# Folding the cross-attention's query and output weights into keys and values, and routing masks turned by transposes

## The chip, the core and the metric

The kernel runs on one core of one Trainium2 chip, as one program in which the order of the instructions on every engine is written out by hand and every wait is a semaphore. The metric is the device time of one launch in microseconds (us), the median of several runs; lower is better.

## The reference

One pre-norm decoder layer on x of 4 x 512 x 128 (batch, tokens, channels), in three residual steps. All arithmetic is float32. Cut to what the change touches:

```python
x = x + attn(layernorm(x))           # 16 heads of 64, causal, with a pruning mask made from head 0
x = x + xattn(layernorm(x), ctx)     # 4 heads of 32, 32 context rows of 96 channels per batch
x = x + ffn(layernorm(x))            # 8 experts, each token goes to the one with the highest logit

def xattn(q, kv, Wq, Wk, Wv, Wo, bo):
    qp, kp, vp = q @ Wq.T, kv @ Wk.T, kv @ Wv.T
    qh, kh, vh = (split_heads(t) for t in (qp, kp, vp))
    attn = softmax(einsum('bhqd,bhkd->bhqk', qh, kh) * 32 ** -0.5)
    ctx = merge_heads(einsum('bhqk,bhkd->bhqd', attn, vh))
    return ctx @ Wo.T + bo
```

## The kernel before

**Stages.** The front (about the first 80 us) normalises x, computes head 0's scores of all batches, sums them into F_all and prunes the first batch on VectorE (DVE: max and match_replace rounds). Then come 32 pairs of heads, 8 pairs for each of the four batches. In a pair, TensorE (PE) transposes the probabilities of the pair (L850), computes the next pair's scores (L815), projects queries and keys of a later pair (L789 to L791), spreads the inverse row sums (L880), and forms the values (L827) and the output projection (L837). DVE adds the bias to each score tile (L1273) and scales the values (L1286), ScalarE (ACT) does the exponentials (L625) and copies transposed probabilities out of PSUM (L630), GpSimd (POOL) splits queries and keys into a high and a low part and repeats the inverses (L396). After pair 32 the feed-forward stages of the four batches follow, `feed_forward` of PE, DVE and `side` and `gelus` of ACT; each runs 8 experts x 4 blocks x 3 matmuls (L1120 to L1122) on inputs that DVE multiplies by the routing mask (L1394, L1395), then Gelu on ACT (L728) and the down projection (L1134).

**Cross-attention** of a batch is a chain of small steps that is threaded through other work. For batch 0 it runs in the last 8 pairs: step n of `side_step(n)` belongs to head n of the last batch. n = 3 turns the normalised rows (`ln1`), n = 4 multiplies them by the query weights (`xq`, L1038 here), n = 5 computes scores against `kblk`, a block-diagonal arrangement of the four heads' keys (`xscore`, L984), n = 7 turns the probabilities (`xprobs`), n = 8 multiplies by the block-diagonal values (`context`, L996), n = 9 multiplies by the output weights (`xout`, L1002), n = 11 and 12 make the router's logits, n = 14 turns the routing picks into `maskT16` (`mask`, L1019: four matmuls of `pick3`, 24 columns, with the identity). After steps 3, 4, 7, 8, 11 and others DVE copies the PSUM bank out (L1424) and sets `side_read`, for which PE's transposes of the next pair wait. For batches 1 to 3 the same steps are threaded through the feed-forward stage of the batch before: `xq` at its start (L980), `xscore` after `experts_start`, and `STEP_AT` puts `xprobs` after expert block 7, `context` after 9, `xout` after 11, `ln2` after 21, `logits` after 23, and `mask` after the last. There ACT copies the banks out (L547), `xq`'s and `context`'s too, and PE waits for the copied query (`xq_read`) before `experts_start`.

**Keys and values** are made in the front: PE multiplies ctxT by the key weights into bank 6 and a four-fold copy of it (`ctx4`, made by DVE, L1217) by the value weights into bank 5; ACT copies the diagonal blocks into `kblk` (L657) and `vblk_all` (L663), and POOL copies one batch at a time into `vblk` (L463). PE waits for these copies before `scores(0, 1)` and `scores(0, 2)`.

**Loops.** On PE, DVE, ACT and POOL the feed-forward stages of batches 1 and 2 are one loop body (`Fori(1, B - 1)`); those of batches 0 and 3 are written out.

A float32 matmul stands in the trace as two instructions (a 512-column one as x2, four of 128 columns as x8), a transpose as one, and a matmul of split operands (fp32r) as one for each of its three products.

Of the kernel before, what the change touches and what calls it, by code (L numbers as in the profile page):

```python
# [22 lines left out]
P = 128  # L23
# [32 lines left out]
def program(nc, a, out):  # L56
    with ExitStack() as ctx:  # L57
# [91 lines left out]
        ctx4 = VP[1][0:CD, 0, :].rearrange("p (b h k) -> p b h k", b=B, h=XH)  # L149
        xkT = VP[1][:, 1, 0:B * XKV]  # L150
# [16 lines left out]
        xqT, xpT = work[:, 0:T], work[:, T:2 * T]  # L167
        xcT = xqT
        hnh, hnl = qkh[0][:, 0, :], qkh[0][:, 1, :]
        xm = [qkh[1], qkl[0], qkl[1]]  # L170
        kblk = sb("kblk", [P, B, P])
        vblk_all = sb("vblk_all", [P, B, P])
        vblk = sb("vblk", [P, P])
# [41 lines left out]
        ctx4_ready = sem("ctx4_ready")  # L215
        vx_mm = sem("vx_mm")
        vx_read = sem("vx_read")
        vblk_ready = sem("vblk_ready")
# [26 lines left out]
        xq_mm = sem("xq_mm")  # L245
        xq_read = sem("xq_read")
# [6 lines left out]
        xc_mm = sem("xc_mm")  # L253
        xc_read = sem("xc_read")
# [94 lines left out]
        def _(pool):  # L349
# [112 lines left out]
            def vblk_copy(b):  # L462
                nc.gpsimd.tensor_copy(vblk[:, :], vblk_all[:, bass.ds(b, 1), :].rearrange("p o c -> p (o c)"))\  # L463
                    .then_inc(vblk_ready, 1)

# [20 lines left out]
            for g in range(HEADS):  # L486
# [12 lines left out]
                if g == LAST + 1:  # L499
                    vblk_copy(0)  # L500
                    power(0, LN_EPS)
# [10 lines left out]
                if g == LAST + 13:  # L512
                    vblk_copy(1)
# [9 lines left out]
            def attend_side(b, first):  # L523
                if not first:
                    vblk_copy(b + 1)
                    power(RESULT, FFN_EPS)
# [11 lines left out]
        def _(act):  # L538
# [60 lines left out]
            activation(vblk_all[:, :, :], ones[:, :].unsqueeze(1).to_broadcast([P, B, P]), ACT.Copy, scale=0.0)  # L599
# [60 lines left out]
            act.sem_inc(vx_mm, -1)  # L660
            for h in range(XH):
                s = slice(h * XKV, (h + 1) * XKV)
                last = copy(vblk_all[s, :, s], bank[5][s, :].rearrange("p (b k) -> p b k", b=B)[:, :, s])  # L663
            last.then_inc(vx_read, 1)
# [5 lines left out]

            def q_evac(bank_):
# [939 lines left out]
```

## Time and profile before

| | |
|---|---|
| device time, median of 3 runs | 631.98 us (631.35 to 632.12) |
| the profiled execution: device time | 637.61 us |
| the profiled execution: span of its instructions | 634.8 us |
| PE busy | 571.6 us (90%), 3348 matmuls and transposes |
| DVE busy | 473.4 us (75%) |
| ACT busy | 360.1 us (57%) |
| POOL busy | 218.4 us (34%) |
| mean granted TensorE clock | 0.968 of full |

Times inside the kernel are counted from the start of the span. The profiled execution is 5.6 us longer than the median run, 2.8 us of its time lies outside the span. A line such as L996 is a line of the kernel before; where a helper issues an instruction, the line is the helper's. "Idle" in square brackets is the time that an engine did nothing before an instruction, with what it waited for; a name with a q (PEq, DVEq) is a wait in that engine's own instruction queue, on a semaphore.

### The profile page before, as it was taken

Reading aid. Unit: us, or ns where it says so; the run is one execution under the profiler, and the core shown is the slowest. Engines: PE = TensorE matmul, PEld = TensorE weight load, DVE = VectorE, ACT = ScalarE, POOL = GpSimd, SP = SyncE. Lnnn points to the kernel's source line nnn. Section 1 sums busy time; section 2 is a strip of 40 time slices with the busy share of each in tenths; the row PEclk is TensorE's granted clock in tenths of the full one; section 3 lists DMA queues with packets and bytes.
Section 4 is the critical chain, followed back from the end, with each engine's and each line's share of the span. In section 5 each row is a group of like instructions: output and inputs, shape, how many; then the busy total and the mean of one; then the engine's idle time right before and its main releaser. Section 6 shows DMA issues by size and latency. Waiting matters only on the chain. (4 is left out here: it accounts for less than half of the span.)

```text
span 634.8 us, 11111 instructions
## 1 busy us (share of the span) xinstructions
PE 571.6 (90%) x3348; PEld 382.3 (60%) x3348; DVE 473.4 (75%) x1695; ACT 360.1 (57%) x921; POOL 218.4 (34%) x308
## 2 busy tenths in 40 slices
PE   2899479999979999979999998988969999999994
PEld 0556356666556666656666665654645777777774
DVE  4699999998599999588999646666745838566552
ACT  1464378887868888767888787665651131311201
POOL 3357627544323433323353335323430210201100
PEclk9999879999989999989999999999989999999998
DMA  8100000000000000000000000000000000000000
GB/s 307 63 1 2 1 1 2 2 1 2 2 1 1 2 2 1 2 1 2 0 2 2 1 2 0 2 2 1 1 1 0 2 1 17 1 0 17 1 17 17
DMA packets 4424, 7.55 MB, mean 12 GB/s; under 512 B 601, under 2 KB 3193, under 8 KB 4114
## 3 DMA queue, kind: packets, MB, share of 16 engines
q1 hardware_dynamic: 4370, 6.90, 3.2%
q8 instruction: 25, 0.41, 0.3%
q14 instruction: 29, 0.24, 0.1%
HBM read 5.85 MB, written 1.05 MB: 11 GB/s over the span
## 5 line engine op out<-in xcount | busy, mean ns | idle before, releaser
L625 ACT ACTIVATE prob<-neg,low 128x384 f32<-128x384 f32 (+3 forms) x256 | 140.8, 555 | 26.7 <-DVE low L1273 26.7
L850 PE MATMUL bank<-ident,prob 128*128 128x128 f32 x640 | 91.1, 284 | 17.4 <-DVE low L1273 9.5
L1235 DVE MATCH_REPLACE8 work<-best,work 128x131 f32<-128x131 f32 (+1 forms) x208 | 97.6, 480 | 0.0
L850 PEld LDWEIGHTS bank<-ident,prob 128*128 128x128 f32 x640 | 78.9, 147 | 29.9 <-DVE side_mark L1419 11.1
L630 ACT COPY probT<-bank 128x512 f32<-128x512 f32 x160 | 87.4, 587 | 10.9 <-PE bank L850 10.7
L1227 DVE MAX8 best<-work 128x8 f32<-128x131 f32 (+1 forms) x208 | 88.9, 483 | 0.7
L384 POOL TENSOR_TENSOR qkl<-qk,qkh 128x512 fp32r<-128x512 f32 x64 | 82.4, 1288 | 12.1 <-POOLq L354 11.9
L402 POOL CAST qkh<-qk 128x512 fp32r<-128x512 f32 x64 | 39.3, 615 | 121.0 <-ACT qk L585 121.0
L827 PE MATMUL bank<-probT,VP 128*64 128x128 f32 (+3 forms) x512 | 76.8, 442 | 0.0
L1273 DVE CUSTOM_DVE_ANT_0 neg<-bank,room 128x512 f32<-128x512 f32 (+3 forms) x128 | 55.8, 483 | 21.3 <-PE bank L815 21.3
L815 PE MATMUL bank<-qkh 64*128 64x512 f32 (+3 forms) x256 | 52.1, 403 | 15.9 <-DVE low L1273 12.0
L1273 DVE CUSTOM_DVE_ANT_0 neg<-bank,bias 128x512 f32<-128x512 f32 (+3 forms) x128 | 55.5, 482 | 12.2 <-PE bank L815 12.0
L827 PEld LDWEIGHTS bank<-probT,VP 128*64 128x64 f32 x512 | 31.9, 137 | 37.0 <-issue 36.4
L396 POOL COPY inv_cols<-inv 128x512 f32<-128x512 f32 x32 | 19.6, 612 | 92.6 <-DVE inv L1280 90.0
L625 ACT ACTIVATION_READ_ACCUMULATOR prob<-neg,low 128x1 f32 x256 | 49.0, 191 | 0.0
L815 PEld LDWEIGHTS bank<-qkh 64*128 64x128 f32 x256 | 24.4, 186 | 40.3 <-DVE low L1273 19.7
L360 POOL TENSOR_SCALAR rstd<-mv 128x4 f32<-128x4 f32 x16 | 3.8, 237 | 122.2 <-POOLq L359 122.2
L815 PE MATMUL bank<-qkh,qkl 64*128 64x512 f32 (+3 forms) x256 | 42.2, 325 | 0.0
L815 PE MATMUL bank<-qkl,qkh 64*128 64x512 f32 (+3 forms) x256 | 42.0, 324 | 0.0
L1286 DVE TENSOR_TENSOR room<-bank,inv_wide 128x512 f32<-128x512 f32 x32 | 21.8, 681 | 23.6 <-PE bank L827 23.6
L636 ACT COPY inv_wide<-bank 128x512 f32<-128x512 f32 x32 | 18.8, 586 | 35.5 <-PE bank L880 35.5
L585 ACT ACTIVATE qk<-bank,bq_neg 128x512 f32<-128x512 f32 x32 | 22.0, 689 | 27.0 <-PE bank L791 27.0
(200 smaller groups left out, 1140.5 us busy)
## 6 DMA issues: line engine op xcount, KB each, us to landing
w<-in_w SPq DMA_DIRECT2D x1, 2048.0 KB
x<-in_x SPq DMA_DIRECT2D x4, 256.0 KB, 6.0
w_in<-in_w_in SPq DMA_DIRECT2D x1, 1024.0 KB, 5.6
out<-bias SPq DMA_DIRECT2D x4, 256.0 KB, 2.3
w_proj<-in_w_proj SPq DMA_DIRECT2D x1, 512.0 KB
w_in<-in_w_v SPq DMA_DIRECT2D x1, 512.0 KB
w<-in_w SPq DMA_DIRECT2D x1, 256.0 KB
xwq<-in_xwq SPq DMA_DIRECT2D x1, 64.0 KB
```

The lines of the kernel that those rows point to most:

```text
L384: return nc.gpsimd.tensor_tensor(low_, full, high.bitcast(F32), ALU.subtract)
L402: own(nc.gpsimd.tensor_copy(qkh[i][:, part, :], qk[:, part, :]))
L585: activation(qk[:, part, :], bank[7][:, :], ACT.Identity, scale=scale, bias=bias_).then_inc(qk_read, 1)
L625: activation(tile(prob[h], t), tile(neg[h], t), ACT.Exp, scale=-1.0, bias=low[h][:, t:t + 1], accum_out=total[:, t, h:h + 1]).then_inc(exp ...
L630: copy(probT[:, m, :], bank[4 if m % 2 else 3][:, :]).then_inc(tr_read, 1)
L815: ins = mm(score_tile(p, h, t), q_[i][s, 0, tok(t)], k_[i][s, 1, 0:W[t]], start=(n == 0), stop=(n == 2))
L827: last = mm(bank[5][h * HD:(h + 1) * HD, k * P:T], VP[half % 2][:, k, c], probT_cols(k, h), start=(k == 0), stop=(k == 2))
L850: ins = nc.tensor.transpose(to[:, first + (t - k) * P:first + (t - k + 1) * P], prob[h][:, QOFF[t] + k * P:QOFF[t] + (k + 1) * P], ident[: ...
L1227: v.max(best[:, t, :], row).then_inc(pick_own[t], 1)
L1235: v.match_replace(row, best[:, t, :], row, MARK).then_inc(pick_own[t], 1)
L1273: v.tensor_tensor_reduce(out=tile(neg[h], t), in0=score_tile(p, h, t), in1=tile(bias[b % 2], t), scale=1.0, scalar=3.0e38, op0=ALU.add, op ...
L1286: v.tensor_tensor(y, bank[5][:, :], inv_wide[:, :], ALU.mult).then_inc(y_ready, 1)
```

## The change

The query weights are multiplied into the keys once, in the front: `kfold` is Wq.T times the block-diagonal keys of each batch, so that scores come straight from the normalised rows (`lnT0`, `lnT`). The block-diagonal values are multiplied by the output weights into `vfold`, so that the turned probabilities give the output directly. `xq` and `context` are gone from every batch, with their evacuations (DVE's two copies in the last 8 pairs, ACT's six in the feed-forward stages), their semaphores and waits; POOL's four `vblk` copies and DVE's four `ctx4` copies are gone too. The front has one matmul of 512 columns for `kfold` and four of 128 for `vfold`, two ACT copies of 512 columns, and PE waits for both (`fold_read`) before `scores(0, 1)`. `mask` turns `pick3` by transposes instead of matmuls. PE's loop over batches 1 and 2 is written out; the other engines keep theirs.

```diff
-        ctx4 = VP[1][0:CD, 0, :].rearrange("p (b h k) -> p b h k", b=B, h=XH)
-        xkT = VP[1][:, 1, 0:B * XKV]
+        kblk = VP[1][:, 0, :].rearrange("p (b k) -> p b k", b=B)
+        vblk = VP[1][:, 1, :].rearrange("p (b k) -> p b k", b=B)
...
+        kfold = sb("kfold", [C, B, P])
+        vfold = sb("vfold", [P, B, C])
...
-            copy(xkT[:, :], bank[6][:, P:P + B * XKV]).then_inc(act_own, 1)
-            act.wait_ge(act_own, 1)
-            act.sem_inc(act_own, -1)
             for h in range(XH):
-                s = slice(h * XKV, (h + 1) * XKV)
-                last = copy(kblk[s, :, s], xkT[s, :].rearrange("p (b k) -> p b k", b=B))
+                d = slice(h * XKV, (h + 1) * XKV)
+                copy(kblk[d, :, d], bank[6][d, P:P + B * XKV].rearrange("p (b k) -> p b k", b=B))
+                last = copy(vblk[d, :, d], bank[6][d, 2 * P:2 * P + B * XKV].rearrange("p (b k) -> p b k", b=B))
             last.then_inc(wide_read, 1)
-            act.wait_ge(vx_mm, 1)
...
+            act.wait_ge(fold_mm, 1)
+            copy(kfold[:, :, :], bank[6][:, :].rearrange("p (b k) -> p b k", b=B))
+            act.wait_ge(fold_mm, 2)
+            copy(vfold[:, :, :], bank[5][:, :].rearrange("p (b c) -> p b c", b=B)).then_inc(fold_read, 1)
             qk_part(3)
...
             def side(first):
-                q_evac(0)
                 xs_exps()
                 probs_evac(6)
-                context_evac(6)
...
-            SIDE_TURNS = (3, 4, 5, 7, 8, 9, 11, 12, 13, 14, 15)
+            SIDE_TURNS = (3, 5, 7, 9, 11, 12, 13, 14, 15)
...
             pe.wait_ge(wide_read, 1)
             pe.sem_inc(wide_read, -1)
-            pe.wait_ge(vx_read, 1)
-            pe.sem_inc(vx_read, -1)
+            mm(bank[6][:, :], xwq[:, :], kblk[:, :, :].rearrange("p b k -> p (b k)"), start=True, stop=True)\
+                .then_inc(fold_mm, 1)
+            for b in range(B):
+                last = mm(bank[5][:, tok(b)], vblk[:, b, :], xwo[:, :], start=True, stop=True)
+            last.then_inc(fold_mm, 1)
+            pe.wait_ge(fold_read, 1)
             scores(0, 1)
             scores(0, 2)
...
             def xscore(b, to):
                 for t in range(NT):
-                    last = mm(to[:, tok(t)], xqT[:, tok(t)],
-                              kblk[:, bass.ds(b, 1), :].rearrange("p o c -> p (o c)"), start=True, stop=True)
+                    at = b * T + t * P
+                    last = mm(to[:, tok(t)], lnT[:, at:at + P], kfold[:, b, :], start=True, stop=True)
                 last.then_inc(xs_mm, 1)
...
-            def xout(b, to):
-                pe.wait_ge(xc_read, 1)
-                pe.sem_inc(xc_read, -1)
-                for t in range(NT):
-                    last = mm(to[:, tok(t)], xcT[:, tok(t)], xwo[:, :], start=True, stop=True)
+                for t in range(NT):
+                    last = mm(to[:, tok(t)], xpT[:, tok(t)], vfold[:, b, :], start=True, stop=True)
...
                 for t in range(NT):
-                    last = mm(to[0:3 * E, tok(t)], pick3[:, t, :], ident[:, :], start=True, stop=True)
+                    last = nc.tensor.transpose(to[0:3 * E, tok(t)], pick3[:, t, :], ident[:, :])
                 last.then_inc(mask_mm, 1)
...
             def feed_forward(b, first):
                 if first:
                     ln_read_wait()
-                xq(b + 1, bank[0])
                 if first:
                     pe.wait_ge(side_read, len(SIDE_TURNS))
                     attention_rows(B - 1)
                 else:
                     down()
-                pe.wait_ge(xq_read, 1)
-                pe.sem_inc(xq_read, -1)
                 experts_start()
...
-            with pe.Fori(1, B - 1) as b:
+            for b in range(1, B - 1):
                 feed_forward(b, False)
```

On PE, in the fifth pair of the last batch's eight (step 4), this stood before: the inverses spread, the last four transposes of probabilities, `xq` into bank 4, then the values.

```order
L880 MATMUL bank7<-ident,inv_cols 128x128 x4
L850 MATMUL bank3<-ident,prob0 128x128 x2
L850 MATMUL bank3<-ident,prob1 128x128 x2
L1038 MATMUL bank4<-w_in,xwq 128x512
L827 MATMUL bank5<-probT,VP0 64x512 x2
L827 MATMUL bank5<-probT,VP0 64x384 x2
```

and this stands there in the changed kernel:

```order
L852 MATMUL bank7<-ident,inv_cols 128x128 x4
L822 MATMUL bank3<-ident,prob0 128x128 x2
L822 MATMUL bank3<-ident,prob1 128x128 x2
L799 MATMUL bank5<-probT,VP0 64x512 x2
L799 MATMUL bank5<-probT,VP0 64x384 x2
```

The values follow the transposes at once; the pair with step 8 changes in the same way around `context`.

On PE, at the end of the first feed-forward stage and the start of the loop, before (L1164 is the loop's entry, L1134 the down projection, L1095 and L1103 `experts_start`):

```order
L1122 MATMUL bank5<-qkl0,w1l 128x512
L1019 MATMUL bank6<-ident,pick3 24x128 x4
L1164 UNCONDITIONAL_BRANCH
L1164 ISA
L980 MATMUL bank0<-w_in,xwq 128x512
L1134 MATMUL bank7<-w2,room 128x128 x16
L1095 MATMUL bank0<-maskT16,sel16 128x512
L1095 MATMUL bank1<-maskT16,sel16 128x512
L1103 MATMUL bank2<-maskT16,b1_parts 128x512
```

and in the changed kernel:

```order
L1077 MATMUL bank5<-qkl0,w1l 128x512
L981 MATMUL bank6<-ident,pick3 24x128 x4
L1089 MATMUL bank7<-w2,room 128x128 x16
L1050 MATMUL bank0<-maskT16,sel16 128x512
L1050 MATMUL bank1<-maskT16,sel16 128x512
L1058 MATMUL bank2<-maskT16,b1_parts 128x512
```

`xq` no longer stands between the mask and the down projection, and no branch does.

On PE, in the front, before (L956 and L957 are the last row of `wide` and the keys, L963 the values, L815 `scores(0, 1)`):

```order
L956 MATMUL bank6<-room,ones 128x128
L957 MATMUL bank6<-ctxT,xwk 128x128
L963 MATMUL bank5<-xwv,VP1 128x128 x4
L789 MATMUL bank7<-xh0,kept0 128x512
L790 MATMUL bank7<-xl0,kept0 128x512
L791 MATMUL bank7<-xh0,kept0 128x512
L815 MATMUL bank2<-qkh0 128x384
```

and in the changed kernel:

```order
L928 MATMUL bank6<-room,ones 128x128
L929 MATMUL bank6<-ctxT,xwk 128x128
L931 MATMUL bank6<-ctxT,xwv 128x128
L761 MATMUL bank7<-xh0,kept0 128x512
L762 MATMUL bank7<-xl0,kept0 128x512
L763 MATMUL bank7<-xh0,kept0 128x512
L938 MATMUL bank6<-VP1,xwq 128x512
L941 MATMUL bank5<-xwo,VP1 128x128 x4
```

The two folding steps stand between the projection and the scores.

## Rows read from the trace of the kernel before

**Rows 1.** The page's 40 slices: PE's busy share in tenths

```profile
PE   2899479999979999979999998988969999999994
```

**Rows 2.** Timeline of PE, first feed-forward stage: start us, us, engine, line, operation

```profile
495.83 1.02 PE L996 MATMUL bank<-work,vblk 128*128 128x512 f32 x2
...
496.92 0.39 PE L1121 MATMUL bank<-qkl,w1h 128*128 128x512 f32 x1
497.14 0.40 PE L1122 MATMUL bank<-qkl,w1l 128*128 128x512 f32 x1
...
516.40 1.03 PE L1019 MATMUL bank<-ident,pick 128*24 128x128 f32 x8
517.36 1.13 PE L980 MATMUL bank<-w_in,xwq 128*128 x2
518.32 3.73 PE L1134 MATMUL bank<-w,room 128*128 128x128 f32 x32
```

**Rows 3.** Timeline of PE, two pairs of the last batch, without and with `xq`

```profile
387.65 0.60 PE L850 MATMUL bank<-ident,prob 128*128 128x128 f32 x4
388.18 2.37 PE L827 MATMUL bank<-probT,VP 128*64 128x512 f32 x16
...
403.81 0.60 PE L850 MATMUL bank<-ident,prob 128*128 128x128 f32 x4
404.24 1.02 PE L1038 MATMUL bank<-w_in,xwq 128*128 128x512 f32 x2
405.20 2.37 PE L827 MATMUL bank<-probT,VP 128*64 128x512 f32 x16
```

**Rows 4.** Timeline of DVE, the same pair: scaling the values

```profile
407.62 0.69 DVE L1286 TENSOR_TENSOR room<-bank,inv_wide 128x512 f32<-128x512 f32 x1 [1.50 <-PE bank L827]
```

**Rows 5.** Timeline of DVE, the front: first pruning input, second bias tile

```profile
24.80 0.23 DVE L1249 COPY work<-F_all 128x128 f32<-128x128 f32 x1 [3.76 <-DVEq L1248]
...
79.94 0.55 DVE L1273 CUSTOM_DVE_ANT_0 neg<-bank,bias 128x384 f32<-128x384 f32 x1
```

**Rows 6.** Timeline of ACT, the front: the value blocks' copies

```profile
70.57 1.06 ACT L663 COPY vblk_all<-bank 32x128 f32<-32x128 f32 x4
```

**Rows 7.** Timeline of PE, the last pair: transposes, batch 0's mask, values

```profile
471.63 3.82 PE L850 MATMUL bank<-ident,prob 128*128 128x128 f32 x16 [5.46 <-DVE side_mark L1419]
...
476.09 1.06 PE L850 MATMUL bank<-ident,prob 128*128 128x128 f32 x4
477.08 1.33 PE L1019 MATMUL bank<-ident,pick 128*24 128x128 f32 x8
478.34 2.37 PE L827 MATMUL bank<-probT,VP 128*64 128x512 f32 x16
```

**Rows 8.** One stretch: busy us of PE, PEld, DVE, ACT, POOL; granted clock; DMA, GB/s

```profile
471.00:477.40 6.40, 5.77 (x26) 5.03 (x27) 0.67 (x3) 3.14 (x6) 4.30 (x4) 0.50 0.00 0
```

**Rows 9.** Timeline of all engines, hand-over to the feed-forward stage

```profile
482.67 0.59 ACT L644 COPY room<-bank 128x512 f32<-128x512 f32 x1 [4.89 <-PE bank L837]
...
483.40 0.63 PE L901 MATMUL bank<-ident,room 128*128 128x128 f32 x4
483.61 0.59 ACT L547 COPY work<-bank 128x512 f32<-128x512 f32 x1 [0.35 <-ACTq L546]
...
484.49 0.59 PE L1095 MATMUL bank<-maskT,sel 8*128 8x512 bf16 x2 [0.46 <-PEq L1099]
```

**Rows 10.** Timeline of ACT, end of the first feed-forward stage: the four Gelus

```profile
515.70 2.06 ACT L728 ACTIVATE room<-bank 128x512 f32<-128x512 f32 x4
```

**Rows 11.** Timeline of DVE, second feed-forward stage: normalising, the routing picks

```profile
541.37 1.12 DVE L1194 TENSOR_SCALAR late<-x,mv,rstd 128x128 f32 x4 [0.26 <-DVEq L1192]
...
552.92 0.39 DVE L1387 TENSOR_TENSOR pick<-pick,lmax 128x32 f32<-128x32 f32 x3
```

**Rows 12.** Timeline of PE, second feed-forward stage: `ln2` and `mask`

```profile
544.99 0.60 PE L756 MATMUL bank<-ident,late 128*128 128x128 f32 x4
...
553.46 1.03 PE L1019 MATMUL bank<-ident,pick 128*24 128x128 f32 x8
```

More of the change, by code:

```diff
@@ L166, in program @@
         lnT = w_in[:, 0:2 * D]
-        xqT, xpT = work[:, 0:T], work[:, T:2 * T]
-        xcT = xqT
+        xpT = work[:, T:2 * T]
         hnh, hnl = qkh[0][:, 0, :], qkh[0][:, 1, :]
         xm = [qkh[1], qkl[0], qkl[1]]
-        kblk = sb("kblk", [P, B, P])
-        vblk_all = sb("vblk_all", [P, B, P])
-        vblk = sb("vblk", [P, P])
+        kfold = sb("kfold", [C, B, P])
+        vfold = sb("vfold", [P, B, C])
         mark = sb("mark", [P, 1 + B])
@@ L214, in program @@
         ff_ready = sem("ff_ready")
[L215 to L218, printed above, removed]
+        fold_mm = sem("fold_mm")
+        fold_read = sem("fold_read")
         F_ready = sem("F_ready")
@@ L598, in _ @@
             activation(kblk[:, :, :], ones[:, :].unsqueeze(1).to_broadcast([P, B, P]), ACT.Copy, scale=0.0)
-            activation(vblk_all[:, :, :], ones[:, :].unsqueeze(1).to_broadcast([P, B, P]), ACT.Copy, scale=0.0)
+            activation(vblk[:, :, :], ones[:, :].unsqueeze(1).to_broadcast([P, B, P]), ACT.Copy, scale=0.0)
             act.wait_ge(wide_mm, 1)
@@ L669, in ln_evac @@
                 from_bank(dst, bank[bank_][:, :], ln_mm, ln_read)
-            def q_evac(bank_):
-                from_bank(xqT, bank[bank_][:, :], xq_mm, xq_read)
             def xs_exps():
@@ L957, in _ @@
             mm(bank[6][:, P:P + B * XKV], xwk[:, :], ctxT[:, :, :].rearrange("p b k -> p (b k)"), start=True,
+               stop=True)
+            mm(bank[6][:, 2 * P:2 * P + B * XKV], xwv[:, :], ctxT[:, :, :].rearrange("p b k -> p (b k)"), start=True,
                stop=True).then_inc(wide_mm, 1)
             pe.wait_ge(v_read, NT)
-            pe.wait_ge(ctx4_ready, 1)
-            pe.sem_inc(ctx4_ready, -1)
-            for b in range(B):
-                last = mm(bank[5][:, tok(b)], ctx4[:, b, :, :].rearrange("p h k -> p (h k)"), xwv[:, :],
-                          start=True, stop=True)
-            last.then_inc(vx_mm, 1)
             pe.wait_ge(qk_read, 3)
@@ L1035, in side_step @@
                     ln1(0, side)
-                if n == 4:
+                if n == 5:
                     ln_read_wait()
-                    mm(side[:, :], xwq[:, :], lnT0, start=True, stop=True).then_inc(xq_mm, 1)
-                if n == 5:
-                    xq_read_wait()
-                    xscore(0, side)
+                    for t in range(NT):
+                        last = mm(side[:, tok(t)], lnT0[:, tok(t)], kfold[:, 0, :], start=True, stop=True)
+                    last.then_inc(xs_mm, 1)
                 if n == 7:
                     xprobs(0, side)
-                if n == 8:
-                    context(0, side)
                 if n == 9:
@@ L1106, in _ @@
             MASK_AT = {NF * (e - 2): e for e in range(2, E)}
-            STEP_AT = {7: xprobs, 9: context, 11: xout, 21: ln2, 23: logits}
+            STEP_AT = {7: xprobs, 11: xout, 21: ln2, 23: logits}
             def experts(steps, b):
@@ L1214, in _ @@
             last.then_inc(wide_ready, 1)
-            dve.wait_ge(load_rest, REST)
-            for h in range(XH):
-                last = v.tensor_copy(ctx4[:, :, h, :], ctxT[:, :, :])
-            last.then_inc(ctx4_ready, 1)
             def pick_best(tiles_=range(NT), again=True):
@@ L1434, in side_step @@
                     side_copy(n, lnT0, side, ln_mm, ln_read)
-                if n == 4:
-                    side_copy(n, xqT, side, xq_mm, xq_read)
                 if n == 5:
@@ L1443, in side_step @@
                     side_copy(n, xpT, side, xp_mm, xp_read)
-                if n == 8:
-                    side_copy(n, xcT, side, xc_mm, xc_read)
                 if n == 9:
```

30 lines of the change are left out of this document (2 added, 28 removed).

## The prediction

> **What bounds the kernel now.** I read the page's slices first. PE shows 8 or 9 tenths nearly everywhere after the front, and 9 in every slice but the last from about 480 us on, where the feed-forward stages run [rows 1]. So in the last quarter a PE instruction that goes away shortens the kernel by the distance that it put between its neighbours, unless another engine's result is then late. I next read PE's timeline there for those distances [rows 2], and then the last eight head pairs, where PE is at times the last and at times waits for DVE. There the question is what DVE waits for: in the pair with `xq` DVE stands idle for 1.50 us until PE's values are done [rows 4], so PE leads. The front is DVE's: pruning runs without a gap from 24.80 us until the first bias tiles, of which the second starts at 79.94 [rows 5]. The chain of waits that ended last reaches back only into the last loop's end and says nothing about the places of this change, so I follow each place by its neighbours.
>
> **The change part by part.** The sum is made against the profiled execution.
>
> *The front, removed.* DVE's four `ctx4` copies end before a wait of 3.76 us for the first pruning input, which PE, ACT and POOL make [rows 5]. They go at no gain; that wait covers them. ACT's zeroing of the two block buffers stays.
>
> *The front, added.* After the projection PE now waits for nine small copies of ACT, makes `kfold` and `vfold`, and waits for two wide copies. Before, the four value blocks' copies took 1.06 us and ended at 71.6 [rows 6], just behind four copies of keys like them, and the scores followed. Now the same eight copies come before the first folding matmul, so they end near 71.6 again. `kfold` is a 512-column float32 matmul, 0.96 us by the spacing of `xq` [rows 2], `vfold` four of 128 columns, 0.96 by the spacing of the mask's four [rows 2]; two ACT copies of 0.59 [rows 9] follow, partly beside them. With `vfold`'s matmuls beside `kfold`'s copy that is 0.96 + 0.96 + 0.59, so it ends near 74.1, 2.5 us later than before. Queued behind this wait are the scores, ACT's `qk_part(3)` and POOL's split of it. DVE first needs a tile of `scores(0, 1)` at 79.94 [rows 5], and they start near 74.1, so over 5 us are left, and PE's next work waits for DVE's tiles. Cost nothing; if that cover were gone, each us of lateness would be paid in full. The bounds are 0 and 0, since DVE's pruning is independent of all of it.
>
> *`xq` and `context` in the last pairs.* From the last transposes to the values it is 0.53 us in a pair without a side step (388.18 less 387.65) and 1.39 with `xq` (405.20 less 403.81) [rows 3]: 0.86 us. `context` in the pair of step 8 is a matmul of the same shape at the same place, 0.86. The value tiles come earlier by that, DVE waits for them [rows 4], so all that follows moves. DVE's two bank copies that go lie in gaps of DVE (it is idle before the next step anyway) and give nothing of their own. Gain 1.72, between 1.2 (if part of it turns into a wait on DVE) and 1.9.
>
> *Batch 0's mask.* As matmuls it takes 1.26 us (478.34 less 477.08) before the last pair's values. Four transposes took 0.53 at full clock [rows 3] and 0.99 just ahead of it [rows 7], where the granted clock is half (0.50 of 2.4 GHz, so 1.2 GHz) [rows 8]. The stretch ends in this place, so I take 0.76 for the transposes: gain 0.5, bounds 0.27 and 0.73. DVE waits for this mask and then for the values, so it counts.
>
> *The hand-over.* The first `xq` of the feed-forward stage hides a wait: `attention_rows` (L901) begins at 483.40, and ACT's copy that it needs, 482.67 plus 0.59, ends at 483.26 [rows 9]. PE will stand there idle instead. But `experts_start` (L1095) waited for ACT's copy of the query, 483.61 plus 0.59, and began at 484.49 [rows 9]. Without it, it can begin 0.53 after 483.40 (four transposes), at 483.93. Gain 0.56, bounds 0.4 and 0.6.
>
> *`xq` in the two stages of the loop.* From `xq` to the down projection it is 0.96 us [rows 2], and the second time the same; the first Gelu block, which the down projection needs, is ready a quarter of 2.06 us after 515.70, at 516.3 [rows 10], and the down projection would now begin near 516.9; later blocks come each 0.5 us and are used each 0.92. ACT's copy of the mask still ends before the down projection does. Gain 1.92, bounds 1.7 and 2.0. The copies on ACT that go (0.59 each) lie in idle time.
>
> *`context` in three stages.* From L996 to the second matmul behind it is 1.09 us, where the rate of the experts' matmuls is 0.22 (497.14 less 496.92) and one matmul stands between: 0.87 each [rows 2]. Gain 2.61, bounds 2.4 and 2.65. DVE's slack shrinks by this much: it finishes normalising at 542.49, and PE begins `ln2` at 544.99 [rows 11, 12]. 2.5 us of slack become 1.6, so nothing new waits.
>
> *The masks of three stages.* From mask to next instruction 0.96 [rows 2], as transposes 0.53 [rows 3]: gain 0.43 each, 1.29; bounds 0.9 (0.3 each, as if a transpose of the picks took longer) and 2.0 (rival A's 0.25 more each). PE's wait for the picks stays as it is: DVE ends them at 553.31 and the mask begins at 553.46 [rows 11, 12], but the logits that DVE needs also come earlier, by as much as PE.
>
> *The written-out loop.* Nothing: the loop's entry lies between mask and `xq`, and that distance is the 0.96 of eight matmul instructions alone. The code is longer, but the first stage is straight code that is run once, and PE is at 9 tenths there [rows 1]. POOL's four `vblk` copies lie in idle time.
>
> Sum: 0 + 1.72 + 0.5 + 0.56 + 1.92 + 2.61 + 1.29 = 8.6 us. The profiled execution goes from 637.6 to 629.0 with a span of 626.2, and the median, 5.6 us lower, from 631.98 to **623.4 us**.
>
> A rule that bears on the masks: the Trainium skill, page "TensorE: Matmul & The Clock Gate", section Terms, says that transpose mode is four times faster for float32. By that a mask would fall from 0.96 to 0.24 and the sum would rise by 0.29 for each of four, to 9.8. The rows have 0.53 for four transposes with 128 columns, not 0.24, so the sum stays with the row.
>
> **The rivals.**
>
> *A, the masks are cheaper than other transposes.* The picks have 24 columns, the transposes that I measured by have 128. If the loading of the stationary side sets the pace, a mask costs less than 0.53. Against it: as matmuls with 24 columns they cost 0.96, the same as `xq`. At best 0.25 each is gained on four: 622.4.
>
> *B, the clock stays low longer.* PE runs at 1.2 GHz from 471.0 to past 477.4, after a wait for DVE of 5.46 us, although it is busy from 471.63 on with transposes only [rows 7, 8]. It rises soon after the matmuls of the mask begin. If the transposes do not raise it, the last pair's values (2.3 us at full clock) run at half; also, PE's new idle 0.9 us at the hand-over may add a low stretch. Price up to 2.3, say 2: 625.4. Against it: nothing else in the change alters when PE is idle by more than 1 us.
>
> For B stands a rule of the Trainium skill, the same page, section "Part 4: PE-mode transpose": it says the high clock does not engage for transposes. Rows 8 agree in that the clock is half over a busy stretch of transposes, but do not tell whether the mask's matmuls raised it. By the rule the time would be that of B.
>
> *C, the freed time comes back as waits in the feed-forward stages.* DVE has a full queue from one `experts_start` to `ln2`. If its slack of 2.5 us is spent elsewhere (a semaphore that comes late, POOL's power step), `context`'s 2.61 and half of `xq`'s gain come back as waits of PE: 623.4 + 3.5 = 626.9. Against it: PE is at 9 tenths in all these stages now [rows 1].
>
> *D, slower.* The place is the start of the feed-forward stages: with `xq` gone PE stands idle before `attention_rows`, and the experts could then run at 1.2 GHz for a long stretch. Each us at half clock costs half a us, so it decides from 17 us on: 17 / 2 = 8.6. At 24 us the time would be 635.4. Against it: the low stretch of the rows lasted a little over 6 us after an idle time of 5.46 us, six times the new one [rows 7, 8], and no new wait breaks the stages up.
>
> That the change does not do what it says can be left out: in the order of PE's instructions `xq` and `context` are gone and no other matmul replaces them outside the front.
>
> **How the numbers follow.** A measurement of this kernel can tell about 0.2% (1.3 us) from no change. The forecast 623.4 has a chance of 0.64, A 0.10, B 0.14, C 0.08, D 0.02, and 0.02 are left for several losses together that end within 0.2%. The bounds of the terms add to 6.9 and 9.9, of which the ends will hardly come together; with A below and B above the range is 621.6 to 626.4. C and D are left out. Faster by over 0.2%: 0.96; within: 0.02; slower: 0.02.
>
> **What would show it right or wrong.** In the changed profile, the values follow the last transposes after 0.53 us in the pairs of steps 4 and 8; `experts_start` begins about 0.55 us after `attention_rows`; block 10 follows block 9 at the experts' rate of 0.22 us a matmul; the mask takes about 0.53 us to the down projection; the span from the first `attention_rows` to the end is 6.4 us shorter (0.56 + 1.92 + 2.61 + 1.29), and what lies before it 2.2 us. PE stays busy at 20.0 of 20 us in the stages. Wrong would be: a new wait of PE for `xm_ready` or `hn_ready` (C), a granted clock of 0.50 past the last pair's mask (B), a mask of less than 0.4 us (A), or a first bias tile later than 79.3 us (the fold in the front).

## The result and the profile after

The changed kernel runs in **624.68 us** (median of 5, 622.21 to 625.94) against 631.98 for the kernel before: ratio 0.9861, 95% interval 0.9831 to 0.9890. In a second comparison (run 6 below) it took 623.01 us (621.56 to 625.24), ratio 0.9848 (0.9823 to 0.9872). The two medians lie 7.3 us apart (0.9884), inside the first interval. The forecast was 623.4.

The two profiled executions are further apart than the medians. The one of after took 622.21 us with a span of 620.4, 14.4 us less than the 634.8 of before. So a comparison row by row has to say which part of these 14.4 us comes from the change.

The page's slices of after, PE and the granted clock, in tenths:

```profile
PE   3899489999979999979999999898859999999994
PEclk9999879999989999998999999899998999999998
```

PE has 9 tenths in the stages as before [rows 1]. The timeline of PE, first feed-forward stage, the counterpart of [rows 2] (start us, us, engine, line, operation):

```profile
487.19 0.40 PE L1076 MATMUL bank<-qkl,w1h 128*128 128x512 f32 x1
487.43 0.39 PE L1077 MATMUL bank<-qkl,w1l 128*128 128x512 f32 x1
487.66 0.39 PE L1075 MATMUL bank<-qkl,w1h 128*128 128x512 f32 x1
...
507.35 0.60 PE L981 MATMUL bank<-ident,pick 128*24 128x128 f32 x4
507.79 3.74 PE L1089 MATMUL bank<-w,room 128*128 128x128 f32 x32
```

Where `context` stood, behind block 9, block 10 now follows at the experts' rate: 0.24 and 0.23 us. From mask to down projection it is 0.44 us where before mask and `xq` took 1.92. PE's timeline in the pair of step 4, the second pair of [rows 3], and DVE's, the counterpart of [rows 4]:

```profile
400.32 0.60 PE L822 MATMUL bank<-ident,prob 128*128 128x128 f32 x4
400.85 2.37 PE L799 MATMUL bank<-probT,VP 128*64 128x512 f32 x16
```

```profile
403.27 0.69 DVE L1234 TENSOR_TENSOR room<-bank,inv_wide 128x512 f32<-128x512 f32 x1 [2.29 <-PE bank L799]
```

The values follow the transposes after 0.53 us. DVE still waits for them, 2.29 us now, since it no longer copies the query in between. PE in the last pair and at the hand-over, the counterparts of [rows 7, 9]:

```profile
464.85 3.82 PE L822 MATMUL bank<-ident,prob 128*128 128x128 f32 x16 [5.47 <-DVE side_mark L1367]
468.46 1.06 PE L852 MATMUL bank<-ident,inv_cols 128*128 128x128 f32 x4
469.31 0.99 PE L822 MATMUL bank<-ident,prob 128*128 128x128 f32 x4
470.13 0.60 PE L981 MATMUL bank<-ident,pick 128*24 128x128 f32 x4
470.67 2.37 PE L799 MATMUL bank<-probT,VP 128*64 128x512 f32 x16
...
475.73 0.63 PE L873 MATMUL bank<-ident,room 128*128 128x128 f32 x4 [0.77 <-ACT room L628]
476.29 0.60 PE L1050 MATMUL bank<-maskT,sel 8*128 8x512 bf16 x2
```

Batch 0's mask takes 0.54 us where it took 1.26. PE now waits 0.77 us for ACT ahead of `attention_rows` (L873), and `experts_start` (L1050) follows after 0.56 us instead of 1.09.

From the first `attention_rows` to the end it is 620.4 - 475.73 = 144.7 us, and it was 634.8 - 483.40 = 151.4: **6.7 us less** (forecast 6.4). What lies before it is 7.7 us shorter (forecast 2.2). PE's landmarks (and DVE's first one) of before and of after show where:

| landmark | before | after | gained so far |
|---|---|---|---|
| first pruning input, DVE | 24.80 | 21.54 | 3.3 |
| first transposes behind the front | 82.80 | 79.55 | 3.3 |
| first side step, last batch | 395.30 | 392.00 | 3.3 |
| pair of step 6 | 412.21 | 407.86 | 4.35 |
| pair of step 10 | 442.00 | 436.79 | 5.2 |
| pair of step 12 | 455.08 | 448.31 | 6.8 |
| first `attention_rows` | 483.40 | 475.73 | 7.7 |

The front's 3.3 us and 1.6 us between steps 10 and 12 were in no term. The rest, 2.8 us, lies around `xq`, `context` and batch 0's mask; the section on why the prediction was right says how much of it is theirs.

### The profile page after: what moved, and what is told of

It is laid out like the page before. It is cut to its first block and busy times, and to the rows that moved or that the text cites. A ratio compares the mean times of both kernels' runs of the same rounds, so it can differ in the third digit from the quotient of the medians.

```text
span 620.4 us, 11006 instructions
## 1 busy us (share of the span) xinstructions
PE 557.6 (90%) x3320; PEld 374.6 (60%) x3320; DVE 471.3 (76%) x1687; ACT 356.0 (57%) x916; POOL 217.5 (35%) x304
## 3 DMA queue, kind: packets, MB, share of 16 engines
HBM read 5.85 MB, written 1.05 MB: 11 GB/s over the span
## 5 line engine op out<-in xcount | busy, mean ns | idle before, releaser
L822 PE MATMUL bank<-ident,prob 128*128 128x128 f32 x640 | 89.7, 281 | 15.6 <-DVE side_mark L1367 7.9
L822 PEld LDWEIGHTS bank<-ident,prob 128*128 128x128 f32 x640 | 77.4, 145 | 27.7 <-DVE side_mark L1367 11.2
```

Source lines behind the costliest of these rows:

```text
L822: ins = nc.tensor.transpose(to[:, first + (t - k) * P:first + (t - k + 1) * P], prob[h][:, QOFF[t] + k * P:QOFF[t] + (k + 1) * P], ident[: ...
```

## The experiments

Ratios are to the kernel before on the same chip. Two kernels with equal ratios need not have equal profiled executions, for a reason that shows in the first four runs.

**1. The loop alone.**

```diff
-            with pe.Fori(1, B - 1) as b:
+            for b in range(1, B - 1):
                 feed_forward(b, False)
```

> The kernel before, with PE's loop over the feed-forward stages written out and nothing else. My theory (the written-out loop costs nothing and gives nothing): ratio 1.000, no distance between two instructions of PE changes in the stages. A rival, that the loop's entry and turn cost PE a branch each: up to 0.5 us faster. The profile of this run is also a second look at the front of the kernel before. There L772's eight matmuls took 4.60 us at 16.38, and the eight of the changed kernel 2.39 at 16.44, with the same instructions ahead of them. If that was the chance of one execution, the time of L772 here may be either; if it belongs to the kernels, it is 4.6 here.

Ratio 0.9988 (0.9967 to 1.0009): no change beyond the interval. The length of a feed-forward stage, from one mask to the next, is 547.57 - 510.48 = 37.09 us, and it was 37.06. The front is the surprise. PE's timeline of before, of after and of this kernel, at the first score matmuls:

```profile
16.38 4.60 PE L772 MATMUL bank<-VP 64*128 64x128 f32 x8 [0.95 <-PEq L910]
20.91 1.11 PE L756 MATMUL bank<-ident,room 128*128 128x128 f32 x4
```

```profile
16.44 2.39 PE L744 MATMUL bank<-VP 64*128 64x128 f32 x8 [0.95 <-PEq L882]
18.77 0.66 PE L728 MATMUL bank<-ident,room 128*128 128x128 f32 x4
```

```profile
16.70 2.39 PE L772 MATMUL bank<-VP 64*128 64x128 f32 x8 [0.95 <-PEq L910]
19.03 0.66 PE L756 MATMUL bank<-ident,room 128*128 128x128 f32 x4
```

This kernel has the front of before, instruction for instruction, and yet the short rows, and its first transposes start at 79.58 us. The same eight matmuls take 4.60 us in one execution and 2.39 in another: in the first PE still runs at half its rate, in the second no longer. The granted clock reads 1.00 in both, so this half rate is read from the durations. In run 8, where PE has matmuls ahead of its first input, the same matmuls take 4.60 us and the granted clock is 0.50:

```profile
16.00:18.00 2.00, 2.00 (x5) 1.22 (x5) 1.81 (x8) 0.55 (x2) 1.65 (x8) 0.50 0.94 401
```

The 3.3 us of the front come with the execution and not with the change.

**2. The masks alone.**

```diff
-                last = mm(to[0:3 * E, tok(t)], pick3[:, t, :], ident[:, :], start=True, stop=True)
+                last = nc.tensor.transpose(to[0:3 * E, tok(t)], pick3[:, t, :], ident[:, :])
```

> The kernel before, with the four routing masks turned by transposes and nothing else. The prediction's terms: three masks at 0.43 us and batch 0's at 0.5, 1.8 us faster (ratio 0.997). The changed kernel's profile had 0.54 us for batch 0's mask where the kernel before had 1.26, so 2.0 us. Rival A of the prediction (0.25 us less for each mask): 2.8 us. Rival B (with no matmuls in the mask, the clock stays at 1.2 GHz past the last pair's values): 0 to 0.5 us slower. In the profile: 0.53 from the mask to the down projection (0.96 before). Here the whole of the last pair stands as before, so the granted clock at the values behind the mask decides B.

Ratio 0.9968 (0.9940 to 0.9996), 2.0 us. PE at the second mask of its stages:

```profile
551.80 0.60 PE L1019 MATMUL bank<-ident,pick 128*24 128x128 f32 x4
552.58 1.02 PE L980 MATMUL bank<-w_in,xwq 128*128 x2 [0.18 <-issue]
```

At the first mask the query's matmul follows after 0.43 us (515.37, 515.80), and the down projection 0.86 behind it, not 0.96 as before. So a mask of transposes frees 0.53 us of its own and 0.10 of the instruction behind it. Here, at the loop's turn, it is 0.78 us, and PE stands idle for 0.18 us in which it waits for nothing that the profile shows. In the last pair PE has these rows:

```profile
475.55 1.06 PE L850 MATMUL bank<-ident,prob 128*128 128x128 f32 x4
476.40 1.00 PE L1019 MATMUL bank<-ident,pick 128*24 128x128 f32 x4
477.33 2.38 PE L827 MATMUL bank<-probT,VP 128*64 128x512 f32 x16
```

The values run at full clock (2.38 us), against rival B. But the mask itself takes 0.93 us here, not 0.54 as in after: most of it still lies at half clock.

**3. Masks and loop together.** Both edits above.

> The kernel before with the transposed masks and the written-out loop, nothing else. With the transposes alone, PE stands 0.18 us idle between the second mask of the stages and the query's matmul behind it, 0.78 us from one to the next where the first stage has 0.43: that is the loop's turn. My theory: it shows only behind the short mask, and with the loop written out the distance is 0.43 in each stage. The rival (it belongs to that stage, not to the loop): 0.78 again.

One execution, 631.25 us. The distances are 0.43 and 0.44 us (513.01 to 513.44, 549.43 to 549.87), and the stage is 549.43 - 513.01 = 36.42 us. By the second mask's two distances, 0.78 and 0.44, the loop's turn costs about 0.35 us, but only once the mask ahead of it is short.

**4. `context` put back.**

```diff
-            for b in range(B):
-                last = mm(bank[5][:, tok(b)], vblk[:, b, :], xwo[:, :], start=True, stop=True)
-            last.then_inc(fold_mm, 1)
...
-                    last = mm(to[:, tok(t)], xpT[:, tok(t)], vfold[:, b, :], start=True, stop=True)
+            def context(b, to):
...
+                mm(to[:, :], vblk[:, b, :], xpT, start=True, stop=True).then_inc(xc_mm, 1)
...
+                    last = mm(to[:, tok(t)], xcT[:, tok(t)], xwo[:, :], start=True, stop=True)
```

In this kernel the value blocks stand turned (channels on the rows, keys on the columns), so the cross-attention's output is another one; shapes and counts are those of `context` before.

> The changed kernel with the output weights out of the values again: `context` is a matmul of its own in the pair of step 8 and in three feed-forward stages, and the values' blocks are kept unfolded (the keys stay folded, the masks stay transposes). By the terms of the prediction 0.86 + 2.61 = 3.5 us slower than the changed kernel, so 0.992 of the kernel before if the changed one is at 0.9861. A rival, that `context`'s time in the stages came back as waits (C): less than 2 us slower. Another, that the earlier front of the changed kernel (first bias tiles 3.3 us earlier) comes of `vfold`: then the front of this one is late again, 82.8 us at the first transposes instead of 79.6.

Ratio 0.9918 (0.9887 to 0.9948): 3.6 us above the changed kernel by its first ratio, 4.4 by its second, each to about 2.6 us. The stage is 547.91 - 512.34 = 35.57 us against 542.07 - 507.35 = 34.72 of after: 0.85. No time came back as waits. Its front was late (first transposes at 82.65 us), as the second rival had it; but the front of run 1 was early without `vfold`, and those of runs 7 and 9 are late with it, so that is the difference between executions of run 1 again.

**5. `xq` put back.**

```diff
+            def xq(b, to):
+                mm(to[:, :], xwq[:, :], lnT[:, b * T:(b + 1) * T], start=True, stop=True).then_inc(xq_mm, 1)
...
-                    last = mm(to[:, tok(t)], lnT[:, at:at + P], kfold[:, b, :], start=True, stop=True)
+                    last = mm(to[:, tok(t)], xqT[:, tok(t)], kblk[:, b, :], start=True, stop=True)
...
+                pe.wait_ge(xq_read, 1)
+                pe.sem_inc(xq_read, -1)
                 experts_start()
```

> The changed kernel with the query weights out of the keys again: `xq` is a matmul of its own in the pair of step 4 and in three feed-forward stages, with ACT's copy of the query behind it (the values stay folded, the masks stay transposes). By the terms of the prediction 0.86 + 0.56 + 1.92 = 3.3 us slower than the changed kernel, so 0.991 of the kernel before if the changed one is at 0.9861. In the profile: `experts_start` 1.1 us behind `attention_rows` instead of 0.56, and 0.9 us more between mask and down projection. A rival, that the hand-over's part goes elsewhere because PE has an idle time of 0.77 us there in the changed kernel: 2.7 us.

Ratio 0.9922 (0.9892 to 0.9952), 3.9 and 4.7 us above the changed kernel, as uncertain as in run 4. The stage is 544.49 - 508.92 = 35.57 us, 0.85 more than after, and `experts_start` comes 1.08 us behind `attention_rows` (476.80, 477.88).

**6. The changed kernel again, and with its masks as matmuls.**

> The changed kernel once more, so that the others of this call stand beside it on one chip. Ratio 0.986 to the kernel before. The front is the question: in the profiles so far the first long row of PE's work (eight score matmuls at 16 us) took 4.6 us in three executions and 2.4 in three, in kernels of either kind, and the first bias tiles followed 3 us later or earlier. If that is chance of the execution, this one may show either.

> The changed kernel with its four masks as matmuls with the identity again, and all else as changed. By the profile's distances (0.44 against 0.96 in three stages, 0.54 against 0.99 to 1.26 for batch 0) 2.1 us slower than the changed kernel; by the prediction's terms 1.8; by rival A 2.8; by rival B no slower at all.

Ratios 0.9848 (0.9823 to 0.9872) and 0.9902 (0.9882 to 0.9922), so 3.4 us apart. The profiles give less. The stage with matmuls is 543.49 - 508.14 = 35.35 us, 0.63 more, and so are the other stages. The last experts, though, take 1.55 us more with not one instruction different. One stretch, of the kernel with masks put back and then of the changed kernel (busy us of PE, PEld, DVE, ACT, POOL; granted clock; DMA):

```profile
586.00:590.00 4.00, 4.00 (x11) 3.14 (x12) 3.60 (x13) 0.00 (x0) 0.00 (x0) 0.57 0.02 4
```

```profile
586.00:590.00 4.00, 4.00 (x16) 2.61 (x16) 3.56 (x16) 0.00 (x0) 1.26 (x2) 1.00 0.00 0
```

A stretch at half clock (0.57 over the four microseconds) costs 1.7 us, in the midst of steady matmuls. The masks alone are 3 x 0.63 + 0.45 (batch 0's, 0.98 us from 470.47 to 471.45, against 0.53) = 2.3 us. Such a stretch sits at 442 to 447 us in before (the 1.6 us of the table above), at 587 to 591 with `xq` back and at 590 to 593 with `context` back; both profiles of the changed kernel lack it. PE is busy throughout there, so it is paid in full, and it is larger than the difference between 3.4 and 2.3 us. It may have enlarged the results of runs 4 and 5 too. Put back one at a time, `context`, `xq` and the masks cost 10.9 to 12.5 us together by the ratios, where removing all of them gave 8.8 to 9.6; by the rows they are 3.4 + 3.1 + 2.3 = 8.8 us. Each of the three profiles has such a stretch near 590 us; whether the ratios hold one each is not shown.

**7. PE kept busy ahead of the last pair.**

```diff
+            def warm(n, to):
+                for _ in range(n):
+                    mm(to[:, :], ident[:, :], kfold[:, :, :].rearrange("p b k -> p (b k)"), start=True, stop=True)
...
+                if p == PAIRS_ALL - 1:
+                    pe.wait_ge(side_read, side_done(2 * p) - 1)
+                    warm(6, bank[4])
                 transpose_probs(p, 0)
```

> The changed kernel with six idle matmuls (identity by the folded keys, 512 columns, into a bank that nobody reads then) put into PE's wait of 5.47 us ahead of the last pair. They take 6 x 0.86 = 5.2 us. The theory, that the half clock of the last pair follows from this wait: the granted clock stays at 1.00 there, the 5.3 us from the first transposes to the mask become 2.7, and the kernel is 2.5 us faster than the changed one (0.982 of before). The rival, that it follows from the transposes themselves: the clock is 0.50 from 465 to 469 us all the same, no gain.

Ratio 0.9828 (0.9805 to 0.9852), 1.3 us below the changed kernel, within the intervals. PE's timeline, then two stretches of this kernel:

```profile
460.69 5.31 PE L950 MATMUL bank<-kfold,ident 128*128 128x512 f32 x12
466.35 1.09 PE L822 MATMUL bank<-ident,prob 128*128 128x128 f32 x8 [0.35 <-DVE side_mark L1374]
```

```profile
466.00:470.00 4.00, 3.24 (x27) 2.75 (x27) 0.40 (x3) 2.63 (x6) 3.54 (x4) 1.00 0.00 0
478.00:482.00 4.00, 4.00 (x13) 2.77 (x12) 3.34 (x6) 0.63 (x1) 0.00 (x0) 0.57 0.00 0
```

The half clock of the last pair is gone, with the transposes as before: it followed from the wait. From the pair's first transposes to `attention_rows` it is 475.40 - 466.35 = 9.05 us instead of 10.80 (475.61 - 464.81, second profile of the changed kernel), so 1.75 us are gained there and not the 2.5 expected; PE now waits 0.33 us for ACT between the transposes. And a new stretch at half clock stands at 478 to 482 us and costs 1.7 us.

**8. Every wait filled, the front's too.** As run 7, with `warm(8, bank[7])` ahead of the first pair, `warm(3, side)` ahead of the last batch's first side step, and 22 matmuls of 128 columns before the first input.

> As the kernel with six idle matmuls ahead of the last pair, and also: 22 of 128 columns before the first input arrives (PE waits there to 9.9 us), eight of 512 columns in the wait ahead of the first pair (7.7 us), three in the wait of 2.96 us ahead of the last batch's first side step. By the theory the front gains 1 to 2 us and always shows the short row (2.4 us), the first pair up to 2 us where DVE does not end the wait, the place at 392 us 1.7 us, the last pair 2.5: 6 to 7 us faster than the changed kernel (0.975 of before). The rival, that DVE ends most of these stretches: 2.5 to 4 us. A third, that the power or clock of PE is taken back elsewhere for the added work: no gain.

Ratio 0.9806 (0.9783 to 0.9828), 2.6 us below the changed kernel, so the lower end of the expectation's rival and not the 6 to 7 us of its theory. The matmuls at the start did not help: the score matmuls after them took 4.60 us again. Those of the front moved the half clock from 80 us to 88, behind the next wait for DVE (3.16 us). At 392 us the stretch was gone.

**9. The waits where PE leads.** `warm(6, bank[5])` ahead of the last pair, `warm(3, side)`, and:

```diff
+                if n == 0 and b in (1, 2):
+                    warm(4, bank[5])
                 if ahead:
                     scores(p + 1, 1)
...
                     pe.wait_ge(side_read, len(SIDE_TURNS))
+                    for _ in range(3):
+                        mm(bank[3][:, 0:P], ident[:, :], ones[:, :], start=True, stop=True)
                     attention_rows(B - 1)
```

> The changed kernel with idle matmuls in five of PE's waits: four of 512 columns ahead of the score matmuls at 181 and 279 us (PE waits there 3.62 us for DVE), three ahead of the last batch's first side step (2.96 us), six ahead of the last pair (5.47 us), and three of 128 columns ahead of the first `attention_rows` (0.77 us), behind which the kernel with six alone had a new stretch at half clock from 478.6 to 481 us; nothing in the front. The changed kernel loses 12.4 us of clock (the sum over its stretches of length times one less granted clock), 2.2 of it at 80 us, where DVE rules. The theory that a wait of PE is what brings each stretch: all but the first go, up to 6 us faster than the changed kernel (0.976 of before). A rival, that a stretch only moves to the next wait, as the one at 81 us moved to 88 when its wait was filled: 2 to 3 us (0.981).

**618.19 us** (615.80 to 620.04), ratio 0.9768 (0.9731 to 0.9805), the fastest kernel of this study, 5.1 us below the changed one by its second ratio and 5.9 by its first. The same four stretches of the changed kernel (second profile) and of this one:

```profile
180.00:190.00 10.00, 8.89 (x50) 5.74 (x50) 7.45 (x24) 4.47 (x11) 2.57 (x4) 0.67 0.00 1
278.00:288.00 10.00, 9.33 (x54) 6.26 (x54) 8.39 (x33) 5.51 (x16) 3.77 (x5) 0.83 0.00 0
390.00:400.00 10.00, 7.95 (x42) 5.59 (x43) 7.25 (x21) 4.54 (x12) 2.45 (x4) 0.83 0.01 2
...
462.00:472.00 10.00, 7.19 (x36) 5.75 (x38) 2.81 (x13) 3.52 (x6) 4.51 (x5) 0.66 0.00 0
```

```profile
180.00:190.00 10.00, 9.81 (x59) 5.42 (x59) 10.00 (x34) 5.38 (x14) 2.44 (x3) 1.00 0.00 1
278.00:288.00 10.00, 9.84 (x67) 5.90 (x65) 9.79 (x40) 6.62 (x21) 4.35 (x5) 1.00 0.00 0
390.00:400.00 10.00, 8.98 (x54) 5.77 (x54) 6.96 (x21) 4.54 (x11) 3.34 (x4) 1.00 0.00 1
418.00:424.00 6.00, 5.39 (x23) 3.60 (x23) 5.36 (x17) 3.40 (x11) 1.59 (x1) 0.72 0.01 1
462.00:472.00 10.00, 9.03 (x56) 5.21 (x55) 3.53 (x13) 3.13 (x6) 4.29 (x4) 1.00 0.00 0
```

All four half clocks are gone, and one new stretch of 1.7 us stands at 418 to 424, right behind a wait of 1.93 us. The profiled execution is 2.9 us shorter than that of the changed kernel, though its front ran the late way (82.56 us against 79.66).

**10. The cover of the fold.**

```diff
+            for _ in range(12):
+                mm(bank[6][:, :], xwq[:, :], kblk[:, :, :].rearrange("p b k -> p (b k)"), start=True, stop=True)
             mm(bank[6][:, :], xwq[:, :], kblk[:, :, :].rearrange("p b k -> p (b k)"), start=True, stop=True)\
                 .then_inc(fold_mm, 1)
```

> The changed kernel with twelve more 512-column matmuls like the keys' fold in the front, ahead of it, 12 x 0.86 = 10.3 us. The fold's end moves from 70.3 to 80.6 us (in an execution with the early front); DVE wants the first scores at 76.7. So the cover of some 6 us is gone, and 4.0 to 4.6 us are paid: ratio 0.993. If the front had no such cover, all 10.3 would be paid (1.002); if the half clock at the first pair goes with PE's wait, up to 2.2 come back (0.989).

> As the kernel with twelve more folding matmuls, with four: 3.4 us more in the front. My theory (the front's cover is 5 us or more): the first transposes at 79.5 us or at 82.8 as in the executions before, and PE's wait ahead of them 4.3 us instead of 7.7 (or 6.2). The rival (no cover): 3.4 us later.

With twelve the ratio is 1.0020 (0.9993 to 1.0046), 10 to 11 us above the changed kernel where 4.0 to 4.6 were expected; with four there is one execution, of 628.87 us. DVE, with twelve and then with four:

```profile
76.36 0.69 DVE L1223 CUSTOM_DVE_ANT_0 neg<-bank,bias 128x512 f32<-128x512 f32 x1 [0.20 <-DVEq L1133]
84.50 0.56 DVE L1223 CUSTOM_DVE_ANT_0 neg<-bank,bias 128x384 f32<-128x384 f32 x1 [7.44 <-PE bank L787]
```

```profile
74.75 0.69 DVE L1223 CUSTOM_DVE_ANT_0 neg<-bank,bias 128x512 f32<-128x512 f32 x1 [0.20 <-DVEq L1133]
77.74 0.56 DVE L1223 CUSTOM_DVE_ANT_0 neg<-bank,bias 128x384 f32<-128x384 f32 x1 [2.29 <-PE bank L787]
```

Twelve took 10.4 us (70.70 to 81.08) and DVE waited 7.4, so the cover was 2.9 us in that execution, not 5.5; with four, 5.2 us (part of them at half clock, 0.68 from 69.0 to 74.3), it was 2.9 too. That leaves some 2.5 us of the 10: the half-clock stretches of that profile add to 15.3 us, those of the changed kernel's first one to 12.4 (length times one less granted clock). Whether they follow from the delay was not tried apart. The expectation's guess that the half clock at the first pair goes with the wait failed: it stood at 88 to 92 and again at 94 to 102 us.

## Why the prediction was right, and where not

The sign, the size and the places came as forecast. By the profiles the change is worth 14.4 less 3.3 of the front and 1.6 of the stretch at 442 us, so 9.5 us, against 8.6; the two measured ratios say 8.8 and 9.6, the first medians 7.3. That the 1.6 us are chance is not shown: all four profiles of kernels with `xq` and `context` both in place (before, runs 1 to 3) have a half-clock stretch between 420 and 448 us, and of the other ten only those of run 9 and of run 10 with twelve matmuls. If it goes with the kernel, the rows give 11.1 us.

*The front, 0:* right. `kfold` starts at 67.71 us, `vfold` is copied at 70.31, and the next wait, ahead of the first transposes, is for DVE. "Over 5 us are left" holds in the first profile of after: in run 10 the scores had to start 0.83 us before DVE's tile, so DVE's 76.69 less (70.37 + 0.83) is 5.5. In run 9, with the late front as in before, the scores start at 73.38 (74.1 forecast) and DVE's tile at 79.70, which is 5.5 again. But in run 10 the cover was 2.9. The step took DVE's times as fixed, and they are not: the pruning ran 2.6 us quicker there (last section). The "3.76 us of cover" for `ctx4` holds.

*`xq` and `context` in the last pairs, 1.72:* 0.86 and 0.86, as forecast. The table's first step has 1.05, but 0.2 of it arise ahead of `xq`, where the half clock lies otherwise (from one pair's first transposes to the next ones 401.63 - 398.75 = 2.88 us before, 398.14 - 395.47 = 2.67 after).

*Batch 0's mask, 0.5 (0.27 to 0.73):* not shown to be wrong. In these two profiles it gave 0.72, and the transposes ahead of it took 0.82 instead of 0.99: together 0.9. But the clock rises at this place, earlier in one execution and later in another: transposes and mask together took 2.25, 1.61 and 1.86 us where the mask was matmuls (before, runs 1 and 6), and 1.17 to 1.78 where it was transposes and the wait ahead was not filled (after 1.36, run 2 1.78). The clock can rise in mid-transposes. Two stretches of after, from the last transposes to the mask's end, and the values:

```profile
469.31:470.67 1.36, 1.36 (x10) 1.07 (x9) 0.00 (x0) 0.92 (x2) 0.00 (x0) 0.71 0.00 0
470.67:473.00 2.33, 2.33 (x18) 1.02 (x17) 0.69 (x2) 0.25 (x1) 0.00 (x0) 1.00 0.00 0
```

*Hand-over, 0.56:* 0.53. *`context` in three stages, 2.61:* 3 x 0.85 by run 4, so 2.55. No new wait came, as the slack had said: DVE ends normalising at 532.18 and PE begins `ln2` at 533.60 in the second stage, so 1.4 us are left (1.6 forecast).

*`xq` in two stages, 1.92, and the masks of three, 1.29:* together 3.6 instead of 3.21. The split was wrong: `xq` is worth 0.85 (run 5), and a mask 0.63 (run 6), since it also delayed the instruction behind it by 0.10. **The term that was mis-sized is the mask's price,** "from mask to next instruction 0.96, as transposes 0.53": that reads the whole cost from one distance. With 0.44 for the transposes and 0.10 behind, three masks gave 1.9 us, not 1.29. Of the 0.9 us between 8.6 and 9.5 these are 0.6; `xq` takes 0.2 back; the rest, about 0.5, is where the clock rose in the two executions (0.2 ahead of `xq`, about 0.4 at batch 0's mask, less 0.1 in the small terms). So part of the closeness is luck: errors of either sign in the sum, and a difference between executions as large as they are. Rival A's size, 9.6 us, came near for another reason: it put the picks' transposes at 0.28 us, and they take 0.44.

*The written-out loop, 0:* right as measured alone (run 1), but the reason was incomplete. The turn is hidden by eight matmuls and not by four transposes; without the loop written out, the masks give 0.35 us less (runs 2 and 3, with `xq` in place; without `xq` it was not measured).

*Rival B* fell: at the values the granted clock is 1.00 with no matmul in the mask. So of the rule of the Trainium skill, page "TensorE: Matmul & The Clock Gate", section "Part 4: PE-mode transpose", by which the high clock does not engage for transposes, the trace shows the opposite: PE did nothing but transposes from 464.85 to 470.67 and the clock rose among them. The other rule of that page (section "Terms"), transposes four times faster for float32, would have four in 0.24 us by the prediction's estimate; the trace has 0.44. *Rivals C and D* did not come in the changed kernel. A half-clock stretch at D's place showed in run 7: 1.7 us at 478 to 482, a fifth of the 8.6 that D needed.

## What to carry to other kernels

Where PE leads, an instruction that is taken out gives the distance between its neighbours; measure that distance with the instruction behind it included, since a small one can delay its successor (0.10 us here) and hide the turn of a loop (0.35). Before profiles of two kernels are compared, look for what differs ahead of PE's first changed instruction: here 3.3 of 14.4 us did. And where PE waits some us for another engine and leads afterwards, matmuls whose result nobody reads can pay when they fill the wait: 0.8 to 0.9% here, beside the 1.4 to 1.5% of the change.

## What the runs showed of the hardware

**PE's rate differs from one execution to the next of the same instructions.** Fourteen profiles, two of them of the changed kernel, show the front early (2.39 us for the eight score matmuls, 2.65 in one) or late (4.60), and stretches at 0.50 that cost 1.7 us each, some at changing places. Differences of this size are in the spread of a kernel's times (628.8 to 637.6 us for before); that they make up all of it is not shown.

**A wait brings the half clock, in four places in nearly every profile** (180, 279, 392 and 465 us, behind 3.62, 3.62, 2.96 and 5.47 us), and filling it takes the half clock away (runs 7 to 9); in the front it moved to the next wait (run 8).

**DVE is held up beside POOL.** The pruning of batch 0 from its third tile to the first bias took between 32.95 and 35.56 us in the fourteen profiles, 35.53 and 34.31 in the two of the changed kernel. The timeline of DVE and POOL, of its first and of its second profile:

```profile
40.54 1.85 DVE L1197 COPY work<-F_all 128x384 f32<-128x384 f32 x2
40.73 1.37 POOL L376 TENSOR_TENSOR xl<-xnT_all,xh 128x512 fp32r<-128x512 f32 x1
```

```profile
41.86 0.70 DVE L1197 COPY work<-F_all 128x384 f32<-128x384 f32 x2
...
42.69 1.26 POOL L376 TENSOR_TENSOR xl<-xnT_all,xh 128x512 fp32r<-128x512 f32 x1
```

Two DVE copies take 1.85 us beside POOL's subtraction and 0.70 ahead of it. This meeting costs 1.15 us, and the front that came to it 1.3 us later missed it and was only 0.1 us later at the first bias (76.07 and 76.17). That such meetings make up the whole spread of the pruning is not shown. The Trainium skill, page "SBUF — State Buffer", section "SBUF: two separate sides", says that the two engines share a pair of ports as an exclusive lock, for a DVE operation in a two-port mode or with two inputs from SBUF; these rows agree with a lock, and do not show the mode of the copies.
